# A longer pipeline in the attention sums, all plain node groups behind it, and earlier mask loads in the sorts of a four-layer graph kernel

### What does this kernel compute?

```python
def ref(x, src, dst, edge_attr_16, edge_type_8, ...):
    ei = stack([src, dst])
    # L0: logits = el[src] + er[dst] + rel_w[etype]; softmax over the edges of one dst;
    #     out = segment_sum(a * x[src], dst)
    x = layernorm(x + L0(x, ...))
    # L1: x @ W_self + mean over neighbours(x[src]) @ W_neigh + b
    x = layernorm(x + L1(x, ...))
    # L2: segment_sum((x @ W)[src] * (edge_attr @ edge_w), dst) + b
    x = layernorm(x + L2(x, ...))
    # L3, twice: the first four messages of a node, blanks filled in, are sorted feature by
    #     feature, weighed by cw and added to a*x; then a batch norm over all nodes
    x = layernorm(x + L3(x, ...))
    return x
```

### What was edited?

Four things change together.

1. Attention: `own` runs three batches behind, its transposes stand around the sums, it has two PSUM banks (the second is lent by `SegTotals`), the one-hots are made one batch ahead, and SyncE stores `own` two batches later in its order.
2. Plain groups: all 98 follow the attention batches; the neighbour mean has none. The biased rows go to a buffer of their own (`xm`), and ScalarE, not VectorE, waits for the store of two groups earlier. The neighbour mean's `finish` is now one batch behind, `put` and `store` two.
3. Gathers: GpSimd's loops are written out, and the indices are read straight from the tables.
4. Sorts: the mask load waits for the third of five links, the later pair is one operation, and in the first sorts ScalarE's queue has the stores.

```diff
 class PlainLayer:
+        self.xm = [env.sb(ctx, f"x2_biased{b}", [P, W, D]) for b in range(2)]
...
-        wait_past(dve, self.stored[b], 16 * i)
-        wait_past(dve, self.multiplied, m - 1)
-        nc.vector.tensor_tensor(self.x3[b][:, :, 0:D], self.xb[b][:], self.bias[:].unsqueeze(1).to_broadcast([P, W, D]),
+        wait_past(dve, self.normed, m - 1)
+        nc.vector.tensor_tensor(self.xm[b][:], self.xb[b][:], self.bias[:].unsqueeze(1).to_broadcast([P, W, D]),
                                 ALU.add).then_inc(self.biased, 1)
...
-    def put(self, act, m, b):
+    def put(self, act, m, i, b):
         act.wait_ge(self.ln.ready, m + 1)
+        wait_past(act, self.stored[b], 16 * i)
+        wait_past(act, self.multiplied, m - 1)
         for k in range(W):
-            ins = self.ln.scaled(self.x3[b][:, k, 0:D], self.x3[b][:, k, 0:D], k)
+            ins = self.ln.scaled(self.x3[b][:, k, 0:D], self.xm[b][:, k, :], k)
...
 def attention_phase
-    ET = early // 2
+    ET = NA // HG // 2
...
             @block.sync
                         sp.dma_start(flat(s0[b][:]), edge_rows[1][bass.ds(s * P, P), :]).then_inc(dst_loaded[b], 16)
-                        if not first:
-                            store_own(s - 2, b)
+                        if not (isinstance(i, int) and i < 2):
+                            store_own(s - 4, b)
...
             @block.vector
                     for b in range(2):
-                        bt.onehots(dve, s, b)
                         if behind:
-                            bt.carry(dve, s - 1, 1 - b)
-                            finish(s - 1, i - 1 + b, 1 - b)
-                        if not first:
-                            own(s - 2, i - 1, b)
+                            bt.carry(dve, n - 1, 1 - b)
+                        if not (last and b == 1):
+                            bt.onehots(dve, n + 1, 1 - b)
                         if behind:
-                            ln.factors(dve, s - 1)
+                            finish(n - 1, i - 1 + b, 1 - b)
+                        if third(i, b):
+                            own(n - 3, i - 2 + b, 1 - b)
+                        if behind:
+                            ln.factors(dve, n - 1)
...
             @block.scalar
-                        bt.take(act, s, b)
+                        for h in range(2):
+                            if third(i, b):
+                                turn(n - 3, h)
+                            if not first:
+                                put(n - 2, i - 1, b, h)
+                        if not (first and b == 0):
+                            ln.root(act, n - 1, t["eps"])
+                        bt.take(act, n, b)
                         if not first:
-                            turn(s - 2)
-                        if behind:
-                            ln.root(act, s - 1, t["eps"])
-                            put(s - 1, i - 1 + b, 1 - b)
-                            store(s - 1, 1 - b)
+                            store(n - 2, b)
...
             @block.tensor
+                        if third(i, b):
+                            turn(n - 3, 1 - b, 0)
+                        if not (first and b == 0):
+                            give_back(n - 1, 1 - b)
+                        if third(i, b):
+                            turn(n - 3, 1 - b, 1)
                         pe.wait_ge(arrived[b], 16 * (i + 1))
-                        bt.sums(pe, s, b, g[b])
-                        if not (first and b == 0):
-                            give_back(s - 1, 1 - b)
-                        if not first:
-                            own(s - 2, b)
+                        bt.sums(pe, n, b, g[b])
+                        if third(i, b):
+                            project(n - 3, 0)
+                            project(n - 3, 1)
...
 def neighbour_mean_phase (GpSimd; the other gathers change alike)
-                def body(i, first, last):
-                    for b in range(2):
-                        n = 2 * i + b
-                        pool.wait_ge(idx_ready, n + 1)
-                        wait_past(pool, bt.summed, 2 * (n - 1))
-                        pool.sem_inc(begun, 1)
-                        for k in range(K):
-                            pool.indirect_dma_start(
-                                out=g[b][:, k, :], out_offset=None, in_=T1[:, :],
-                                in_offset=bass.IndirectOffsetOnAxis(ap=gi[b][:, k:k + 1], axis=0),
-                                bounds_check=bound, oob_is_err=False).then_inc(arrived[b], 16)
-                rounds(pool, IT, body, peeled=2)
+                for n in range(NB):
+                    b = n % 2
+                    wait_past(pool, bt.summed, 2 * (n - 1))
+                    for k in range(K):
+                        j = n * K + k
+                        pool.indirect_dma_start(
+                            out=g[b][:, k, :], out_offset=None, in_=T1[:, :],
+                            in_offset=bass.IndirectOffsetOnAxis(ap=t["gmap"][:, j:j + 1], axis=0),
+                            bounds_check=bound, oob_is_err=False).then_inc(arrived[b], 16)
...
             @block.vector
-                        bt.carry(dve, n, b)
+                        if behind:
+                            bt.carry(dve, n - 1, 1 - b)
                         if not (last and b == 1):
                             bt.onehots(dve, n + 1, 1 - b)
-                        if not last:
-                            indices(n + 2, i + 1, b)
...
-                        if not last:
-                            pl.add(dve, n, i, b)
-                        ln.factors(dve, n)
-                        if not last:
-                            pl.factors(dve, n, b)
+                        if behind:
+                            finish(n - 1, i - 1 + b, 1 - b)
+                        if behind:
+                            ln.factors(dve, n - 1)
...
             @block.scalar
+                        if not first:
+                            put(n - 2, i - 1, b)
+                        if behind:
+                            ln.root(act, n - 1, t["eps"])
                         bt.take(act, n, b)
+                        if not first:
+                            store(n - 2, b)
...
 class Sorter
-        wait_past(sp, self.chain, self.STEPS * (n - 1))
+        wait_past(sp, self.chain, self.STEPS * (n - 1) - 2)
...
-        TT(self.later[:, 0, :, :], tiles(self.pair[:, 0, 2:KP + 2]), self.mk[b][:, :, 1, :], ALU.mult)
-        link(TT(self.later[:, 1, :, :], tiles(self.pair[:, 1, 2:KP + 2]), self.mk[b][:, :, 1, :], ALU.mult))
+        link(TT(self.later[:], self.pair[:, :, 2:KP + 2].rearrange("p j (k q) -> p j k q", k=K),
+                self.mk[b][:, :, 1, :].unsqueeze(1).to_broadcast([P, 2, K, P]), ALU.mult))
...
 def first_sorts_phase
             @block.sync
-                        if not (first and b == 0):
-                            stores(n - 1, 1 - b)
...
             @block.scalar
                         take(n, i, b)
                         if not (first and b == 0):
                             take_g(n - 1, i - 1 + b, 1 - b)
+                        store_own(n, b)
+                        if not (first and b == 0):
+                            store_g(n - 1, 1 - b)
```

More of the change, by code:

```diff
@@ L987, in body @@
                     for b in range(2):
-                        s = 2 * i + b
-                        behind = not (first and b == 0)
-                        bt.take(act, s, b)
-                        if not first:
-                            turn(s - 2)
-                        if behind:
-                            ln.root(act, s - 1, t["eps"])
-                            put(s - 1, i - 1 + b, 1 - b)
-                            store(s - 1, 1 - b)
-                rounds(act, IT, body, peeled=2)
[L998 to L1002, removed]
+                        n = 2 * i + b
+                        for h in range(2):
[6 more added lines that the diff above has]
+                        bt.take(act, n, b)
+                        if not first:
+                            store(n - 2, b)
+                rounds(act, IT, body, peeled=2)
+                for n in (NB, NB + 1):
+                    for h in range(2):
+                        turn(n - 3, h)
+                        put(n - 2, IT - 1, n % 2, h)
+                    if n == NB:
+                        ln.root(act, NB - 1, t["eps"])
+                    store(n - 2, n % 2)
+                for h in range(2):
+                    turn(NB - 1, h)
                 def plain(i, first, last):
@@ L1033, in give_back, with turn @@
                         ins.then_inc(returned, 1)
-                def own(n, b):
+                def turn(n, b, h):
                     pe.wait_ge(normed, n + 1)
[L1037 to L1046, removed]
+                    wait_past(pe, copied, 2 * n + h)
+                    for k in range(HALF):
```

(97 more changed lines are left out.)

268 lines of the change are left out of this document (112 added, 156 removed).

### What did one profiled run look like?

The page is one execution under the profiler, slowest core; times in us unless marked ns, Lnnn a source line. Parts: engine busy times, 40 slices in busy tenths (PEclk is TensorE's granted clock), DMA queues, the critical chain, the costliest instruction groups (busy, mean ns, idle before and its releaser), DMA issues. The chain is left out here.

```text
span 6893.3 us, 77793 instructions
## 1 busy us (share of the span) xinstructions
PE 3566.9 (52%) x16603; PEld 2720.8 (39%) x16603; DVE 4669.3 (68%) x13844; ACT 2952.7 (43%) x6882; POOL 3901.2 (57%) x3680
## 2 busy tenths in 40 slices
PE   2444444344444543333336775666666777765553
PEld 1333333243444443333335554434343333335443
DVE  5667766544445655555545665888887999878886
ACT  2666666233333543333335564333331222127776
POOL 4777777677777313333326664555554555535666
PEclk8666666666676666666668997787777888887776
DMA  3666666344333544333338996777775777759997
GB/s 102 231 232 235 242 232 225 84 110 111 121 122 129 156 141 122 121 119 119 119 108 241 271 266 192 233 229 233 232 229 212 248 258 248 248 210 337 343 342 263
DMA packets 921239, 1381.73 MB, mean 200 GB/s; under 512 B 169925, under 2 KB 678936, under 8 KB 889573
## 3 DMA queue, kind: packets, MB, share of 16 engines
q1 hardware_dynamic: 521623, 762.15, 34.9%
q10 hardware_dynamic: 270104, 388.88, 15.5%
q0 software_dynamic: 129440, 229.94, 11.5%
HBM read 762.31 MB, written 624.94 MB: 201 GB/s over the span
## 5 line engine op out<-in xcount | busy, mean ns | idle before, releaser
L472 POOL DMA_INDIRECT rows_src_dst<-in_x,idx x800 | 857.6, 1072 | 298.2 <-issue 253.9
L127 ACT ACTIVATE x<-x,ln_nbias,ln_rstd 128x128 f32<-128x128 f32 x2352 | 936.0, 481 | 102.9 <-DVE ln_nbias L123 102.9
L1107 POOL DMA_INDIRECT rows<-x,gi x400 | 398.4, 996 | 863.6 <-DVE gi L1135 750.9
L760 PE MATMUL products<-x 128*128 128x129 f32 x1568 | 353.8, 415 | 838.9 <-ACT x L127 838.9
L1868 POOL DMA_INDIRECT rows<-x_g,gi x400 | 492.6, 1232 | 485.6 <-DVE gi L1894 350.4
L1655 POOL DMA_INDIRECT rows<-x_g,gi x400 | 493.9, 1235 | 435.7 <-DVE gi L1689 277.9
L760 PEld LDWEIGHTS products<-x 128*128 128x128 f32 x1568 | 327.1, 318 | 861.7 <-ACT x L127 861.7
L112 ACT ACTIVATE ln_std<-ln_var,eps 128x8 f32<-128x8 f32 (+1 forms) x444 | 135.6, 305 | 1153.2 <-DVE ln_var L107 1115.5
L607 PE MATMUL pst<-ident,x 128*128 128x128 f32 x784 | 218.1, 434 | 659.0 <-ACT x L127 659.0
L1273 POOL DMA_INDIRECT rows<-x,gi x400 | 401.4, 1003 | 248.5 <-DVE gi L1320 130.8
L127 ACT ACTIVATE x<-y,ln_nbias,ln_rstd 128x128 f32<-128x128 f32 x1200 | 477.8, 483 | 141.2 <-DVE ln_nbias L123 141.2
(11 more groups left out here) (355 smaller groups left out, 10440.8 us busy)
## 6 DMA issues: line engine op xcount, KB each, us to landing
masks<-sort_masks SPq DMA_DIRECT2D x100, 1024.0 KB
x<-x ACTq DMA_DIRECT2D x98, 1024.0 KB, 4.5
x_g<-x ACTq DMA_DIRECT2D x148, 512.0 KB, 5.6
x<-x ACTq DMA_DIRECT2D x100, 512.0 KB
own<-own SPq DMA_DIRECT2D x100, 512.0 KB, 3.1
held<-held_masks SPq DMA_DIRECT2D x100, 512.0 KB
x<-x SPq DMA_DIRECT2D x98, 512.0 KB, 3.2
x_g<-zeros SPq DMA_DIRECT2D x49, 1024.0 KB
```

What stands on the lines that cost most here:

```text
L127: return self.nc.scalar.activation(out, src, ACT.Identity, bias=self.nbias[:, k:k + 1], scale=self.rstd[:, k:k + 1])
L472: pool.indirect_dma_start(out=g[b][:, s, k, :], out_offset=None, in_=x[:, :], in_offset=bass.IndirectOffsetOnAxis(ap=idx[b][:, s, k:k + 1] ...
L760: ins = self.nc.tensor.matmul(self.psg[:], self.x3[b][:, k, 0:D], self.x3[b][:, k, :], start=begins and k == 0, stop=ends and k == W - 1)
L1107: pool.indirect_dma_start(out=g[b][:, k, :], out_offset=None, in_=T1[:, :], in_offset=bass.IndirectOffsetOnAxis(ap=gi[b][:, k:k + 1], axis=0),
```

### How long did it take before?

| | |
|---|---|
| median of 3 runs | 6883.56 us (6876.67 to 6893.73) |
| profiled execution, its own time | 6895.45 us |
| span of its trace | 6893.3 us |
| VectorE (DVE) busy | 4669.3 us, 68% |
| GpSimd (POOL) busy | 3901.2 us, 57% |
| TensorE (PE) busy | 3566.9 us, 52% |
| ScalarE (ACT) busy | 2952.7 us, 43% |
| data moved | 1381.73 MB, mean 200 GB/s |

### What did the forecast say?

It bounded phases separately: attention by its chain, the neighbour mean by eight gathers, gated sums by DMA. Savings 355 - 175 + 500 + 20 + 85 + 50 = 835 us gave about 6050 us; forecast 6060 us, between 5970 and 6190.

### What happened to the run time?

New time over old: 0.8877, so faster.

The changed kernel takes 6112.54 us (median of 4 runs, 6106.41 to 6113.88) against 6883.7 us in the same comparison: a ratio of 0.8877, 95% interval 0.8862 to 0.8892, or 771 us less. The time lies in the forecast range of 5970 to 6190 us, 53 us above the forecast of 6060 us.

What follows compares the result with a forecast made beforehand.

Steps and rivals of the forecast that it cites:

- the neighbour mean falls to the pace of its eight gathers: Neighbour mean: without plain groups and index copies, eight gathers bound a batch, 11.3 us instead of 21.4; 500 us saved.
- the attention batches lose the waits for the edge rows and for the sums given back: Attention batches: own three behind and its store out of the way leave a 10.8 us chain, from 17.9; 355 us saved.
- GpSimd's node map work would just fit under the phase: Attention phase: node map work ended at about 2310 us, the phase would end near 2350, so it just fits.
- a plain group would take 5.2 us with a buffer of its own: Plain tail: new buffer takes the store wait off VectorE, 5.2 us a group from 6.7; 98 groups add 175 us.
- the first sorts lose 85 us: First sorts: the 83.9 us of waits for masks and values mostly go; with the index copies about 85 us saved.
- the second sorts lose 50 us: Second sorts: VectorE works 825 of 928 us, so 50 us go.
- the gated sums gain 20 us: Gated sums: DMA engines are already busy for 0.91 of the time, so only 20 us are saved.
- The way to a slower kernel: GpSimd's written-out streams fetch late, 2800 gathers 0.5 us dearer; moved groups eat the rest: about 7000 us; slower 0.02.

### Why was the prediction right, and where its steps were off?

The change took the kernel from 6883.7 to 6112.5 us. The main cause is in the neighbour mean: 536 of the 781 us of span that went. Its 50 batches took 21.4 us each because a plain group's work stood in the batch's own chain: TensorE's projection (the product of the sums with `W_neigh`) behind the group's product, that behind two series of eight activations on ScalarE, and ScalarE's next take (its copy of the sums out of PSUM) behind the group's statistics. With no groups inside, a batch takes 10.6 us.

- **That the neighbour mean falls to the pace of its eight gathers: right.** The prediction gave 11.3 us a batch and 500 us; it was 10.6 us and 536 us. It did not say that the order was the fault as much as the groups. With the 48 groups put back, but in an order in which the projection does not wait for their product, the whole took 6153 us, 40 us more than the change; with the old order and no groups, 6117 us. Either remedy is nearly enough alone. That the index copies cost nothing here was not tried apart: before, TensorE waited only 1.6 us for gathered rows in 1050 us of this phase. The new buffer is not the cause: in the old kernel with it the phase still took 1081 us, against 1088.
- **That the attention batches lose the waits for the edge rows and for the sums given back: right, and undersized.** It gave a chain of 10.8 us a batch, 355 us saved; the adds of the sums stand from 1287.6 to 1715.7 us, 8.7 us a batch, where they stood from 1285.8 to 2160.3: 446 us saved. VectorE's waits for the sums that TensorE turns and gives back, 393 us, and TensorE's for the edge rows, 345 us, became 2.5 and 17.4 us. In these 445 us VectorE is busy for 0.89 of the time and the DMA engines for 0.97, so the chain is hardly what sets the pace any more.
- **That GpSimd's node map work would just fit under the phase: wrong, this step failed.** The prediction had the plain groups end near 2350 us and GpSimd's 400 scatters and 400 gathers of the node map at 2310 us, as before. The groups ended at 2291 us, the map's last gather began at 2370 us, and VectorE waited 48 us for the scatters and 81 us for the gathers. Of the 60 us by which the map ended later, 53 are in the gathers themselves (459.5 us busy against 406.2), which VectorE's adds for the groups held up. So the phase lost 151 us, not 180, although batches and groups were faster than forecast. Shown from both sides: the new attention phase put alone into the old kernel made it 168 us faster (6710.4 us), its phase 180, with a wait of 299 us for the map; the old attention batches put back into the new kernel made it 335 us slower (6447.6 us in one run), the phase 317, with no wait for the map's gathers.
- **That a plain group would take 5.2 us with a buffer of its own: right.** The add that opens each of the 98 groups stands from 1777.0 to 2280.1 us, 5.19 us apart.
- **That the first sorts lose 85 us: right in kind, 108 us.** With the mask loads, the stores and the pair of operations as before, the wait for masks was back at 52.5 us and the phase 62 us longer; the other 46 us came with the gathers no longer held up by index copies. The masks had been late because a store ahead of them in SyncE's queue waited for ScalarE (438 us over the phase before); with the stores on ScalarE's queue that wait is gone. That the mask load may now go at the third link of a sort did nothing: SyncE waited there once, for 4.6 us, and before the change not at all.
- **That the second sorts lose 50 us: wrong in size.** They lost 6 us. The index copies and the pair were about 0.5 us a batch at the most. In a stretch of 880 us VectorE's waits for the sorts' values, 24.5 us, went, but its wait behind ScalarE for its own rows rose from 18.4 to 41.2 us and the one for masks from 15.3 to 24.8. The sorts' edits did nothing here: the phase is 1022.5 us without them and 1023.3 us with them.
- **That the gated sums gain 20 us: wrong in sign.** They lost 24 us. With their old loop and index copies put back the phase returned to 643.7 us and the whole came to 6094.7 us. Why the written-out gathers cost time here is open.
- **The way to a slower kernel**, gathers 0.5 us dearer in written-out streams, did not come: in the neighbour mean a gather took 1001 ns against 996 ns before, with 0.3 us between them. Of the gathers that the change wrote out, only those of the first sorts grew much, from 1235 to 1415 ns; written out in the same way, but with the sorts' other edits undone, it took 1280 ns there.

The steps added up to 6050 us, and the forecast was set at 6060, 53 us below the measured time. That it is so close is in part luck, as the misses partly cancel: 36 us more in the neighbour mean and 23 us more in the first sorts, against 29 us less in the attention phase, 44 in the gated sums and 44 in the second sorts.

### What carries over to other kernels?

Filler work put into a loop costs its own time only if no chain of the loop passes through it: look at which instruction follows it in each engine's order, and put it behind the ones that the next batch waits for. Before you sum what a faster loop saves, look for the engine that runs beside the whole phase and ends it: here the same edit was worth 168 us or 335 us by what else filled the phase. Where a load comes late, look at what stands ahead of it in its queue before you change the wait that releases it: here the stores in the queue held the masks back, and an earlier release gained nothing.

### What did the runs show of the hardware?

GpSimd's indirect transfers slowed down when VectorE had long operations with both inputs in SBUF. In the changed kernel the map's gathers ran beside the plain groups, whose add reads two SBUF tiles, and took 1149 ns on average against 1016 ns in the kernel before, where fewer groups ran beside them. The timeline of the changed kernel shows single ones; the second number is the duration in us:

```profile
1999.13 1.22 DVE L720 TENSOR_TENSOR x_biased<-x,bias 128x1024 f32<-128x1024 f32 x1
1999.20 2.01 POOL L830 DMA_INDIRECT gmap<-node_map,gidx  x1 [0.30 <-issue]
...
2001.52 1.00 POOL L830 DMA_INDIRECT gmap<-node_map,gidx  x1 [0.30 <-issue]
```

With only 50 groups behind the attention batches and 48 in the neighbour mean, the same gathers took 1175 ns while groups ran and 996 ns once they had ended:

```profile
L830 POOL DMA_INDIRECT gmap<-node_map,gidx x168 | 197.5, 1175 | 54.5 <-issue 54.5
```

```profile
L830 POOL DMA_INDIRECT gmap<-node_map,gidx x223 | 222.2, 996 | 73.5 <-issue 73.5
```

In the neighbour mean and the gated sums of the changed kernel, where VectorE's large adds read PSUM, a gather took 1001 and 1000 ns. With 48 plain groups put back into the neighbour mean it took 1065 ns there. In the first sorts, where VectorE runs such operations one behind the other, it took 1415 ns.

Which of the two begins first decides. While the groups of the changed kernel ran, 94 gathers began inside such an add, and all but one, which began within 0.01 us of it, took 1.00 us and, within 0.15 us, what was left of the add: 1.64 us on average, 60 us more in all. The 47 gathers in which an add began took 1.00 us, and these adds their usual 1.21 to 1.23 us. The 198 with no add beside them took 1.00 us too.

```profile
2004.12 1.00 POOL L830 DMA_INDIRECT gmap<-node_map,gidx  x1 [0.30 <-issue]
2004.62 1.23 DVE L720 TENSOR_TENSOR x_biased<-x,bias 128x1024 f32<-128x1024 f32 x1
2005.42 1.30 POOL L830 DMA_INDIRECT gmap<-node_map,gidx  x1 [0.30 <-issue]
```

The Trainium skill, SBUF — State Buffer, section "Who interferes with whom", says that a VectorE instruction with two SBUF inputs contends with a GpSimd instruction that reads SBUF, and calls the shared port pair an exclusive lock. The trace agrees for a gather that comes second (it reads its indices from SBUF): the 2.01 us transfer, begun 0.07 us after the add, ends about 0.15 us sooner than the rest of the add and 1.00 us together. It shows no add made longer by a gather that came first.

It cost something here: the attention phase ends on GpSimd, and the 60 us are about what the map's last gather came later than before (2370 against 2310 us).

The other surprise is that taking index copies and their waits away made one phase slower by 24 us while it made the first sorts faster by 46 us; the slowdown was not explained.
